# Layer-2 attention logits as two contiguous rows, gathered by themselves

### What does this kernel compute?

```python
def gat_layer(x, W, a_src, a_dst, bias, src, dst, heads, out_c, concat):
    n = x.shape[0]
    h = (x @ W).reshape(n, heads, out_c)
    al_s = jnp.einsum('nhc,hc->nh', h, a_src)
    al_d = jnp.einsum('nhc,hc->nh', h, a_dst)
    e = jax.nn.leaky_relu(al_s[src] + al_d[dst], NEG_SLOPE)
    m = jax.ops.segment_max(e, dst, num_segments=n)
    ex = jnp.exp(e - m[dst])
    z = jax.ops.segment_sum(ex, dst, num_segments=n)
    alpha = ex / (z[dst] + 1e-16)
    msg = h[src] * alpha[:, :, None]
    out = jax.ops.segment_sum(msg, dst, num_segments=n)
    out = out.reshape(n, heads * out_c) if concat else out.mean(axis=1)
    return out + bias
...
h = gat_layer(x, W1, a_src1, a_dst1, b1, src, dst, heads=8, out_c=96, concat=True)
h = jax.nn.elu(h)
out = gat_layer(h, W2, a_src2, a_dst2, b2, src, dst, heads=1, out_c=768, concat=False)
...
x = x + gnn(_layernorm(x))
x = x + ffn(_layernorm(x))
```

### What was edited?

The two logits of layer 1's rows are made as two rows of 512 elements: the two-column vectors are the stationary operand and the chunk of 512 edges moves past them, one matmul for four. One ScalarE copy replaces two, and one store of two contiguous pieces of 2 KB replaces two stores of 512 elements each. `layer1` has rows of 768 elements and a pad row in front; both logits are in `logits`, and the positions are shifted to fit. In layer 2 the source logit is gathered by itself, so that there are twelve indirect loads per group and not eight; the small ones are issued ahead of the four row loads.

```diff
-RW = D + 1
+RW = D
+PAD = 1
...
-        logit2 = k.sb("logit2", [P, TG, 2])
+        logit2 = s["wraw"][0:2, 0, 0:GE]
...
             def positions(G, W):
                 pool.wait_ge(pos_in[W], 64 * (G - W) + 128)
-                pool.tensor_copy(s["pos"][:, bass.ds(8 * G, 8)], pstage[:, W, :])
+                pool.tensor_tensor(s["pos"][:, bass.ds(8 * G, 8)], pstage[:, W, :], shift_row[:], ALU.add)
...
             def logit_store(g):
-                sp.wait_ge(as_out, 2 * g + 2)
-                sp.dma_start(d["layer1"][bass.ds(g * GE, GE), D:D + 1].rearrange("(t p) o -> p t o", p=P), logit2[:, :, 0:1],
-                             allow_slow_non_contiguous=True).then_inc(st_as, 16)
-                sp.dma_start(d["dst_logit"][bass.ds(g * GE, GE), :].rearrange("(t p) o -> p t o", p=P), logit2[:, :, 1:2],
-                             allow_slow_non_contiguous=True).then_inc(st_as, 16)
+                sp.wait_ge(as_out, g + 1)
+                sp.dma_start(d["logits"][:, bass.ds(g * GE + PAD, GE)], logit2).then_inc(st_as, 16)
...
             def logit2_copy(g):
                 act.wait_ge(as_done, g + 1)
-                wait(act, st_as, 32 * g)
-                for n in range(2):
-                    act.activation(logit2[:, :, n], AS[:, 0:2 * TG].rearrange("p (t n) -> p t n", n=2)[:, :, n], ACT.Identity,
-                                   bias=v2_sum[:, n:n + 1]).then_inc(as_out, 1)
+                act.wait_ge(w2_lo, 1)
+                wait(act, st_as, 16 * g)
+                act.activation(logit2, AS[0:2, :], ACT.Identity, bias=v2_sum[:]).then_inc(as_out, 1)
...
                 if m == 0:
-                    wait(pe, as_out, 2 * g)
-                for t in range(TG):
-                    mm = pe.matmul(AS[:, 2 * t:2 * t + 2], g1[:, m % 3, t * P:(t + 1) * P], v2[:, m, :], start=(m == 0 and t == 0),
-                                   stop=(m == 5), skip_group_check=True)
+                    wait(pe, as_out, g)
+                mm = pe.matmul(AS[0:2, :], v2[:, m, :], g1[:, m % 3, :], start=m == 0, stop=m == 5, skip_group_check=True)
...
                 for j in range(TG):
-                    pool.indirect_dma_start(dlog[:, w, j:j + 1], None, d["dst_logit"],
+                    pool.indirect_dma_start(dlog[:, w, j:j + 1], None, d["logits"].rearrange("n (e o) -> (n e) o", o=1),
                                             bass.IndirectOffsetOnAxis(ap=stage[:, w, j:j + 1], axis=0)).then_inc(raw_in[w], 16)
+                    pool.indirect_dma_start(slog[:, w, j:j + 1], None, d["logits"].rearrange("n (e o) -> (n e) o", o=1),
+                                            bass.IndirectOffsetOnAxis(ap=stage[:, w, 4 + j:5 + j], axis=0)).then_inc(raw_in[w], 16)
+                for j in range(TG):
                     pool.indirect_dma_start(raw[:, w, j, :], None, d["layer1"],
                                             bass.IndirectOffsetOnAxis(ap=stage[:, w, 4 + j:5 + j], axis=0)).then_inc(raw_in[w], 16)
...
             def logit_columns(G, W):
-                dve.wait_ge(raw_in[W], 64 * (G - W) + 128)
+                dve.wait_ge(raw_in[W], 96 * (G - W) + 192)
                 wait(dve, lg_done, G - 1)
-                dve.tensor_tensor(lsum[:], raw[:, W, :, D], dlog[:, W, :], ALU.add).then_inc(lsum_done, 1)
+                dve.tensor_tensor(lsum[:], slog[:, W, :], dlog[:, W, :], ALU.add).then_inc(lsum_done, 1)
...
-        "layer1": nc.dram_tensor("layer1", (EP + 1, RW), F32, kind="Internal").ap(),
-        "dst_logit": nc.dram_tensor("dst_logit", (EP + 1, 1), F32, kind="Internal").ap(),
+        "layer1": nc.dram_tensor("layer1", (PAD + EP + 1, RW), F32, kind="Internal").ap(),
+        "logits": nc.dram_tensor("logits", (2, PAD + EP + 1), F32, kind="Internal").ap(),
```

More of the change, by code:

```diff
@@ L606, in gat_layer_1 @@
         pstage = k.sb("pstage", [P, 2, 8], I32)
+        shift_row = k.sb("shift_row", [P, 2 * TG], I32)
         stats = k.sb("stats", [P, TG, 2, 6])
@@ L611, in gat_layer_1 @@
         consts = k.sb("consts", [P, 3, 2])
-        logit2 = k.sb("logit2", [P, TG, 2])
+        logit2 = s["wraw"][0:2, 0, 0:GE]
         bdef = k.sb("bdef", [P, 3, KC])
-        ldef = k.sb("ldef", [1, 2])
+        ldef = k.sb("ldef", [2, 1])
         negb = k.sb("negb", [P, KC])
@@ L619, in gat_layer_1 @@
         v2 = k.sb("v2", [P, KC, 2])
-        v2_sum = k.sb("v2_sum", [P, 2])
+        v2_sum = k.sb("v2_sum", [2, 1])
         T = [k.ps("p_t0"), k.ps("p_t1")]
@@ L628, in gat_layer_1 @@
          shifted, exp_done, rz, ab_ready, ab_ex, ab_out, h_done, msg_done, agg_done, neg_done, elu_done,
-         g_done, tail_done, rows_out, as_done, as_out, st_as, dflt, w_turned, w_out, w_prod, v2_out, v2_sum_done, v2_ready,
+         g_done, tail_done, rows_out, as_done, as_out, st_as, w2_lo, dflt, w_turned, w_out, w_prod, v2_out, v2_sum_done, v2_ready,
          w2_hi, mask_in) = [
@@ L633, in gat_layer_1 @@
                                       "shifted", "exp", "rz", "ab", "ab_ex", "ab_out", "h", "msg", "agg", "neg", "elu", "g", "tail", "rows",
-                                      "as", "as_out", "st_as", "dflt", "w_turned", "w_out", "w_prod", "v2_out", "v2_sum",
+                                      "as", "as_out", "st_as", "w2_lo", "dflt", "w_turned", "w_out", "w_prod", "v2_out", "v2_sum",
                                       "v2_ready", "w2_hi", "mask")]
@@ L655, in _ @@
             pool.memset(run_sum[:, 0:1], 0.0)
+            pool.memset(shift_row[:, 0:TG], EP + 1 + 2 * PAD)
+            pool.memset(shift_row[:, TG:2 * TG], PAD)
             pool.memset(agg[:, :, GE - 1:GE], 0.0).then_inc(init, 1)
@@ L715, in body @@
                     for kk in range(KC):
-                        pool.tensor_tensor(s["w2s"][:, 1, kk, :], s["wraw"][:, kk, :], s["w2s"][:, 0, kk, :].bitcast(F32),
-                                           ALU.subtract)
+                        ins = pool.tensor_tensor(s["w2s"][:, 1, kk, :], s["wraw"][:, kk, :], s["w2s"][:, 0, kk, :].bitcast(F32),
+                                                 ALU.subtract)
+                    ins.then_inc(w2_lo, 1)
             groups(pool, body)
@@ L730, in row_store @@
                 sp.wait_ge(rows_out, c + 1)
-                sp.dma_start(d["layer1"][bass.ds(g * GE, GE), m * P:(m + 1) * P].rearrange("(t p) j -> p t j", p=P),
+                sp.dma_start(d["layer1"][PAD:PAD + EP][bass.ds(g * GE, GE), m * P:(m + 1) * P].rearrange("(t p) j -> p t j", p=P),
                              rows[:, m % 2, :, :]).then_inc(st[m % 2], 16)
             def logit_store(g):
-                sp.wait_ge(as_out, 2 * g + 2)
-                sp.dma_start(d["layer1"][bass.ds(g * GE, GE), D:D + 1].rearrange("(t p) o -> p t o", p=P), logit2[:, :, 0:1],
-                             allow_slow_non_contiguous=True).then_inc(st_as, 16)
-                sp.dma_start(d["dst_logit"][bass.ds(g * GE, GE), :].rearrange("(t p) o -> p t o", p=P), logit2[:, :, 1:2],
-                             allow_slow_non_contiguous=True).then_inc(st_as, 16)
+                sp.wait_ge(as_out, g + 1)
+                sp.dma_start(d["logits"][:, bass.ds(g * GE + PAD, GE)], logit2).then_inc(st_as, 16)
             mask_load(0)
             sp.wait_ge(dflt, 5)
-            sp.dma_start(d["layer1"][EP:EP + 1, 0:D].rearrange("o (m p) -> p (o m)", p=P), bdef[:, 0, :], allow_slow_non_contiguous=True).then_inc(dflt, 16)
-            sp.dma_start(d["layer1"][EP:EP + 1, D:D + 1], ldef[:, 0:1]).then_inc(dflt, 16)
-            sp.dma_start(d["dst_logit"][EP:EP + 1, :], ldef[:, 1:2]).then_inc(dflt, 16)
+            sp.dma_start(d["layer1"][PAD + EP:PAD + EP + 1, 0:D].rearrange("o (m p) -> p (o m)", p=P), bdef[:, 0, :], allow_slow_non_contiguous=True).then_inc(dflt, 16)
+            sp.dma_start(d["logits"][:, PAD + EP:PAD + EP + 1], ldef[:], allow_slow_non_contiguous=True).then_inc(dflt, 16)
+            sp.dma_start(d["layer1"][0:1, 0:D].rearrange("o (m p) -> p (o m)", p=P), bdef[:, 0, :], allow_slow_non_contiguous=True).then_inc(dflt, 16)
+            sp.dma_start(d["logits"][:, 0:1], ldef[:], allow_slow_non_contiguous=True).then_inc(dflt, 16)
             def body(g, w, nxt, chain):
@@ L764, in _ @@
                 sp.wait_ge(st[w], 16 * 3 * EG)
-            sp.wait_ge(st_as, 32 * EG)
-            sp.wait_ge(dflt, 53)
+            sp.wait_ge(st_as, 16 * EG)
+            sp.wait_ge(dflt, 69)
         @block.scalar
@@ L837, in _ @@
             act.wait_ge(v2_sum_done, 1)
-            act.activation(v2_sum[:], EX[:, 0:2], ACT.Copy, scale=-1.0).then_inc(v2_ready, 1)
+            act.activation(v2_sum[:], EX[0:2, 0:1], ACT.Copy, scale=-1.0).then_inc(v2_ready, 1)
             act.wait_ge(dflt, 4)
-            act.activation(ldef[:], RO[0:1, 0:2], ACT.Copy).then_inc(dflt, 1)
+            act.activation(ldef[:], RO[0:2, 0:1], ACT.Copy).then_inc(dflt, 1)
             act.wait_ge(init, 1)
@@ L1084, in _ @@
             for m in range(KC):
```

(5 more changed lines are left out.)

### Where does the old version spend its time?

The page is one execution under the profiler, slowest core; times in us unless marked ns, Lnnn a source line. Parts: engine busy times, 40 slices in busy tenths (PEclk is TensorE's granted clock), DMA queues, the critical chain, the costliest instruction groups (busy, mean ns, idle before and its releaser), DMA issues. The chain is left out here.

```text
span 1827.7 us, 26861 instructions
## 1 busy us (share of the span) xinstructions
PE 1681.4 (92%) x9004; PEld 1453.9 (80%) x9004; DVE 1053.4 (58%) x2245; ACT 668.0 (37%) x1133; POOL 689.7 (38%) x788
## 2 busy tenths in 40 slices
PE   7999877999999998189999993999999999999999
PEld 7999865777777777178999992888888888888888
DVE  2236127877777764266766643655655655655653
ACT  2434534454545543123232311343343343343341
POOL 4113265856565500335132103434434434434430
PEclk9999758999999999579999996999999999999999
DMA  9322221222222212623232214335435435434431
GB/s 244 73 63 85 48 72 41 71 71 70 76 70 70 77 36 53 130 69 105 87 109 89 87 61 158 104 113 164 138 112 166 136 112 162 139 112 160 142 104 70
DMA packets 110335, 184.84 MB, mean 101 GB/s; under 512 B 38542, under 2 KB 69580, under 8 KB 110142
## 3 DMA queue, kind: packets, MB, share of 16 engines
q1 hardware_dynamic: 89150, 105.09, 17.9%
q0 software_dynamic: 21120, 78.91, 15.4%
HBM read 120.74 MB, written 63.21 MB: 101 GB/s over the span
## 5 line engine op out<-in xcount | busy, mean ns | idle before, releaser
L1879 PE MATMUL f_p_row<-w1s,f_hs 128*128 128x384 f32 x1440 | 286.3, 338 | 0.0
L1032 PE MATMUL a_p_h<-a_xt,w1s 128*128 128x512 f32 x1080 | 281.6, 412 | 0.0
L1433 PE MATMUL b_p_row<-w2s,b_xt 128*128 128x384 f32 x1440 | 273.5, 347 | 0.0
L1863 PE MATMUL f_p_h<-f_xt,w1s 128*128 128x512 f32 x1080 | 269.3, 397 | 0.0
L1433 PEld LDWEIGHTS b_p_row<-w2s,b_xt 128*128 128x128 f32 x1440 | 257.0, 194 | 0.3
L1879 PEld LDWEIGHTS f_p_row<-w1s,f_hs 128*128 128x128 f32 x1440 | 251.9, 189 | 0.0
L1032 PEld LDWEIGHTS a_p_h<-a_xt,w1s 128*128 128x128 f32 x1080 | 205.7, 197 | 42.9 <-issue 2.2
L1863 PEld LDWEIGHTS f_p_h<-f_xt,w1s 128*128 128x128 f32 x1080 | 198.7, 188 | 42.7 <-issue 0.3
L1590 POOL DMA_INDIRECT wraw<-layer,f_stage x80 | 77.6, 970 | 234.3 <-PE f_p_t L1827 231.7
L1715 DVE TENSOR_TENSOR f_xt<-f_p_t,f_xt 128x384 fp32r<-128x384 f32 x160 | 88.6, 554 | 110.7 <-ACT f_xt L1628 110.4
L1602 POOL TENSOR_TENSOR f_x<-f_x,wraw 128x768 f32<-128x768 f32 x76 | 138.6, 1834 | 22.5 <-DMA f_x<-in_x_dram 21.9
(11 more groups left out here) (294 smaller groups left out, 2895.6 us busy)
## 6 DMA issues: line engine op xcount, KB each, us to landing
f_x<-in_x_dram SPq DMA_DIRECT2D x80, 384.0 KB, 5.5
out_dram<-f_res SPq DMA_DIRECT2D x80, 384.0 KB, 5.9
layer<-a_rows SPq DMA_DIRECT2D x60, 256.0 KB, 3.1
layer<-b_rows SPq DMA_DIRECT2D x40, 384.0 KB, 2.3
o_key<-in_dst_dram SPq DMA_DIRECT2D x1, 2500.0 KB, 19.0
o_w1raw<-in_L_gnn_W_dram SPq DMA_DIRECT2D x1, 2304.0 KB, 10.0
wraw<-in_L_gnn_W_dram SPq DMA_DIRECT2D x8, 288.0 KB, 32.4
wraw<-in_L_ffn_w_dram SPq DMA_DIRECT2D x16, 144.0 KB, 9.0
```

Of the source, the lines that this page charges most:

```text
L1032: mm = pe.matmul(out, lhs(x), rhs(y), start=start and i == 0, stop=stop and i == 2, skip_group_check=True)
L1433: mm = pe.matmul(ROW[u % 4][:, 0:HALF], xt[:, w, x, kk, t * P:(t + 1) * P], w2s[:, y, kk, h * HALF:(h + 1) * HALF], start=kk == 0 and i == ...
L1863: mm = pe.matmul(H[(w + m) % 2][:], s["f1"][:, x, kk, m * P:(m + 1) * P], xt[:, w, y, kk, :], start=kk == 0 and i == 0, stop=kk == KC - 1 ...
L1879: mm = pe.matmul(ROW[u % 3][:, 0:HALF], hs[:, x, m, t * P:(t + 1) * P], s["f2"][:, y, m, cols], start=False, stop=m == FC - 1 and i == 2, ...
```

### How long did it take before?

| what | value |
|---|---|
| time before, median of 3 | 1831.73 us (1825.38 to 1834.31) |
| the profiled execution | 1829.8 us, span 1827.7 us |
| mean granted TensorE clock | 0.937 |
| TensorE matmul busy | 1681.4 us (92%) |
| VectorE busy | 1053.4 us (58%) |
| GpSimd busy | 689.7 us (38%) |
| ScalarE busy | 668.0 us (37%) |
| layer 1 groups, 400 to 600 us | TensorE busy 200 of 200 us, clock 0.97 |
| 700 to 800 us (end of layer 1, start of layer 2) | TensorE busy 47.97 of 100 us, clock 0.64 |
| layer 2 groups, 850 to 900 us | TensorE busy 47.28 of 50 us, clock 0.97 |

### What was expected?

TensorE was taken as full in layer 1 and out of cover in layer 2, where a longer gather lengthens the group. Terms +39 - 7 + 8 + 2 = +42 us, taken as +36: 1868 us, range 1847 to 1886.

### What happened to the run time?

New time over old: 1.0254, so slower.

The changed kernel takes 1876.37 us (median of 4 runs, 1872.95 to 1880.14), the kernel before 1830.24 us on the same chip: 1.0254 times as long, 95% interval 1.0221 to 1.0287, which is 46.1 us more. The profiled execution took 1872.95 us, with a span of 1870.8 us.

What follows compares the result with a forecast made beforehand.

Steps and rivals of the forecast that it cites:

- The group term: Layer 2, groups 2 to 9: four more indirect loads lengthen each gather, 8 x 4.9 = +39 us.
- The stretch between the layers: Between the layers: one store of two contiguous rows replaces two stores of 4-byte elements, ending by about 731.5, -7 us.
- The opening of layer 2: First two gathers of layer 2, back to back with TensorE idle: 10 us longer, about 8 showing, +8 us.
- Layer 1: Layer 1, TensorE full: new logit form against eight records taking 0.91 us; over 60 chunks +2 us, or nothing.
- The last step: Whole kernel: the sum of +42 us taken as +36 us, as some waits may overlap.
- The way to the other side: Layer 2 gather: 3072-byte rows without interleaved logit loads land sooner, hiding four issues; about 1822 us, faster 0.06.

### Why the prediction came out as it did

**The main cause.** The change takes the source logit out of the row and loads it by itself: twelve indirect loads per group of 512 edges instead of eight. GpSimd starts one every 1.26 us, VectorE's logit sum waits for all of them, and TensorE's logits wait for that sum. TensorE had next to no cover there: of the eight groups 2 to 9, four waited already (0.2 to 1.1 us), and in the other four the logit columns were ready no more than 1.1 us ahead. So the four issues, 5.03 us from the first issue to the last, came out at TensorE in each of the eight groups: its wait ahead of the logits grew from 2.7 to 52.1 us in all. Put into the kernel before by themselves, four such loads cost 52 us (1886.0 against 1833.7 us) and stretched the row products of layer 2 by 50.1 us; the whole change stretches them by 51.7. With the source-logit loads left out of the changed kernel (the target logit added to itself instead), and the row loads in their old order, it took 1823.0 us against 1829.6 before.

**It is the wait, not the work.** With all twelve loads made, but the eight logit loads awaited on a semaphore of their own, the kernel took 1819.3 us, against 1876.4 us with all twelve awaited together. That is 57 us less, or 60.5 if each is compared with the kernel before in its own round (-14.4 and +46.1); the stretch of the row products is 53.1 us shorter. Since the change, the sum needs nothing of the row; its wait still counted the row loads.

**The group term was right in kind and too small.** The prediction took 4.9 us per group for the longer gather, 39 us for groups 2 to 9; the stretch from layer 2's first to its last row product grew by 51.7. The issues were as forecast, 5.03 us a group; the 4.9 is a little under their own working, 4 x 1.26 = 5.0. The landing of the last rows, which was to be a little longer, stayed at 4.94 us on average over the eight groups. Two things were left out.

First, the clock. Granted clock of TensorE in one group of the changed kernel, by stretches (stretch, length, busy times of TensorE, its weight loads, VectorE, ScalarE and GpSimd, then the clock, DMA share, GB/s):

```profile
950.00:955.70 5.70, 0.00 (x0) 0.00 (x0) 0.31 (x2) 0.00 (x0) 0.99 (x2) 0.96 0.59 205
955.70:957.00 1.30, 1.23 (x6) 0.98 (x7) 1.18 (x3) 0.00 (x0) 0.00 (x0) 0.50 0.00 0
957.00:958.00 1.00, 1.00 (x5) 1.00 (x4) 1.00 (x2) 0.25 (x1) 0.00 (x0) 0.50 0.00 0
...
959.00:960.00 1.00, 1.00 (x8) 1.00 (x7) 1.00 (x2) 0.00 (x0) 0.00 (x0) 1.00 0.70 286
```

and of the kernel before, behind the same point of a group:

```profile
963.00:964.00 1.00, 0.92 (x7) 0.85 (x8) 0.89 (x2) 0.00 (x0) 0.00 (x0) 1.00 0.00 0
964.00:966.00 2.00, 2.00 (x14) 2.00 (x13) 1.73 (x3) 0.63 (x1) 0.00 (x0) 1.00 0.00 0
```

TensorE does nothing for 5.7 us and then works at 0.50, which is 1.2 GHz, until some way past 958 us. The Trainium skill, "TensorE: Matmul & The Clock Gate", section "Part 1: The HAM clock gate", has these two levels of the clock, with the lower one for an idle engine; the trace agrees, 0.50 behind the wait. From the start of the logits to the next turn took 4.88 us (955.77 to 960.65); before, with a wait of 0.81 us and the clock at 1.00, 3.58 us (963.08 to 966.66). So each wait brings about 1.3 us behind it. It isn't all new, though: the kernel before ran at the lower clock in another place, behind the short matmuls `b_p_ex`, in five of its eight groups, and the changed kernel does so there in one. One such stretch of the kernel before:

```profile
918.00:919.00 1.00, 1.00 (x4) 1.00 (x4) 1.00 (x2) 0.00 (x0) 1.00 (x1) 0.50 0.39 148
```

What the clock cost on balance stands in TensorE's busy time over the whole stretch, before and after, for the same matmuls:

```profile
790.90:1103.50 312.60, 301.92 (x1769) 291.76 (x1768) 191.09 (x286) 81.37 (x114) 80.84 (x77) 0.97 0.27 89
781.00:1145.30 364.30, 308.70 (x1768) 296.68 (x1768) 195.58 (x286) 81.34 (x114) 107.54 (x109) 0.93 0.22 77
```

It is +6.8 us.

Second, one group paid twice. In the group numbered 3 GpSimd goes on, right behind its loads, to the low parts of the FFN's weights. The timeline of the changed kernel:

```profile
830.25 5.75 POOL L1200 TENSOR_TENSOR w1s<-wraw,w1s 128x384 fp32r<-128x384 f32 x6
834.14 7.16 DVE L1294 TENSOR_TENSOR b_lsum<-b_slog,b_dlog 128x4 f32<-128x4 f32 x1 [9.66 <-DMA b_raw<-layer,b_stage]
835.97 5.30 POOL L1205 TENSOR_TENSOR w1s<-wraw,w1s 128x768 fp32r<-128x768 f32 x3
...
841.63 1.01 PE L1410 MATMUL b_p_lg<-ident,b_lcol 128*1 128x128 f32 x4 [11.16 <-DVE b_lcol L1296]
```

VectorE's sum of 128x4 elements, 0.16 us elsewhere, ends at 841.30, and GpSimd's last subtraction at 841.27. TensorE waited 11.16 us in this group and 5.9 on average in the seven others, 5.3 us more.

Against these, TensorE's waits for VectorE's running sum, behind unit 5, fell from 6.5 to 3.5 us, and one wait of 1.5 us for its aggregation (`b_agg`) is gone. With this the stretch is accounted for: +49.4 us of waits ahead of the logits (the 5.3 among them), +6.8 of busy time, -3.0 and -1.5, together +51.7.

**The stretch between the layers: the store was right, and the whole a little larger.** The prediction gave -7 us for one store of two contiguous rows in place of two stores of 4-byte elements; the stretch from layer 1's last product to layer 2's start became 9.1 us shorter. From the last logit store's issue to layer 2's start went 2.4 us instead of 9.9, and that is the forecast term, -7.5. The other 1.6 us lie ahead of the issue and were not in the prediction: the last chunk's logits took TensorE 1.02 us (718.09) instead of 1.84 (724.37, at a clock of 0.50), and one store is issued instead of two. Of the two old stores it was the second that took long: into `dst_logit` 10.2 us from issue to landing (median of 10), into column 768 of the rows 3.6. The Trainium skill, "DMA: Bandwidth & Descriptors", section "Specifications", says that transfers under 512 bytes are done as read-modify-write; the two forms here, 4 bytes and 2 KB apiece, lie on either side of that. The times go the same way, but no run here shows the read-modify-write itself, and the 3.6 us of the first store of 4-byte elements show that the size of the pieces is not all of it.

**The opening of layer 2: right in kind, too large.** +8 us was forecast for two gathers in a row while TensorE is idle; from the layer's start to its first row product it was +5.4. The first rows came 5.5 us later relative to the layer's start (24.1 us instead of 18.6), and that was all. The second gather's rows then held VectorE for 1.4 us (it didn't wait for them before), which TensorE didn't feel: its logits of the first two groups stand 14.3 us apart in both traces.

**Layer 1: right.** Two records of 512 columns in place of eight with the chunk as weights: 0.95 us instead of 0.91 per chunk; +2 us forecast, +1.3 measured from layer 1's first to its last product (443.3 to 444.6). In the profiles of four variants with the new form this stretch took 444.5 to 444.7 us, in one with the old form 443.4. TensorE was full before and is full now (busy 200.0 and 199.1 of the 200 us from 400 to 600).

**The last step was the wrong one.** The sum was +42 us, and it was cut to +36 because waits may overlap. The measured change is +46 us. The delay of the gather didn't hide behind other waits: it returned in each group, since the next gather starts at TensorE's turns, which are delayed with it. The time lay in the range, 8 us above the value given. That the measured change lies so near the sum of +42 is in part luck. The group term was 12.7 us too small. Against that, the opening was put 2.6 us too high, the gain between the layers 2.1 us too low and layer 1 0.7 us too high. As measured in the traces the terms add up to +50.6 us (51.7, -9.1, 5.4, 1.3, and 1.3 behind layer 2), and the medians differ by 4.5 us less. Why is open. The first product of layer 1 alone comes anywhere between 262.0 and 276.9 us in seven profiles, and differs by that much between kernels that are the same up to there.

**The way to the other side.** The prediction's strongest rival was that rows of 3072 bytes without logit loads in between land so much sooner that the four issues are hidden. They didn't: the last rows landed 4.94 us after their issue on average, before and after alike. With each row load behind its tile's two logit loads they landed sooner, in 4.17 us, and the kernel took 1876.0 us all the same. Issuing the row loads 1.26 us apart is thus no gain; with the four logit loads left out it made the landing 6.25 us instead of 5.15, and cost 7.8 us of the row products' stretch.

### What carries over to other kernels?

When a value is moved out of a block that is loaded into a small load of its own, move its wait too: count who waits for which load, and let the early, small loads have their own semaphore. Here that wait was worth 57 us, and the contiguous store, around which the change was made, about 8 (9.1 between the layers, less 1.3 in layer 1). Where an engine starts loads one after the other at a fixed rate, and the consumer has no slack, the price of a load is its place in the queue, whatever its size, once per round; look for the slack in the line ahead of the consumer before adding one. And a wait of TensorE can have a second part behind it, at the lower clock: here it stood behind each of the eight waits of 5.5 us and more. Count it against what the kernel already loses to the clock elsewhere.

### What did the runs show of the hardware?

- A tiny VectorE operation, the logit sum of 128x4 elements, stood for 7.16 us beside GpSimd's subtractions in the changed kernel, for 7.95 us in the kernel before with four more loads, and for 7.79 us in the changed kernel with each row load behind its tile's logit loads, each time to within 0.04 us of the end of GpSimd's last one. With the logits awaited by themselves a sum of 128x512 elements stood there instead, for 11.81 us. The Trainium skill, "SBUF — State Buffer", section "Who interferes with whom", says that a VectorE instruction with two inputs in SBUF contends with a GpSimd instruction that reads SBUF, that the port pair they share is an exclusive lock, and that the order of issue decides who blocks. The traces agree that they contend, and the sum stood not through one instruction but through several of 1.0 to 1.8 us each, until the string ended. It isn't always so: beside the same string the small sum took 0.74 us in the kernel before, and 1.01 and 0.19 us in the two kernels without the source-logit loads, where it reads one tensor twice. What decides it, no run shows.
- The mean granted clock is no measure of the change here. The clock by slices of a fortieth of the span, on the page of before and on that of after:

```profile
PEclk9999758999999999579999996999999999999999
```

```profile
PEclk7555569999999997688999997899999999999999
```

  The means are 0.937 before and 0.898 after, but runs of the kernel before alone lie in two groups, at 0.89 to 0.90 and at 0.93 to 0.94, with times that overlap. The difference lies mostly in the first 200 us, where the records say 1.00 before and 0.59 after, while one and the same matmul of the edge sort (128x128, 40 times) took 314 ns there in both, by the median. The Trainium skill, "TensorE: Matmul & The Clock Gate", section "Seeing it yourself", warns that clock events in traces have been seen to be unreliable; these profiles agree.
- The issue rate of indirect loads did not depend on what they load: one every 1.26 us, for 128 elements of 4 bytes and for 128 rows of 3072 bytes alike.
